# Expert routing in a four-layer kernel: expert 0's last chunk moved, counts by a stationary one-hot, weights kept in SBUF

### Which function is being tuned?

```python
# tokens: 2048 x 128, E = 8 experts, D_FF = 512
def _route(tokens, router_w):
    T = tokens.shape[0]
    capacity = int(math.ceil(T / E * 1.25))          # 320
    probs = jax.nn.softmax(tokens @ router_w.T, axis=-1)
    top1_idx, top1_prob = jnp.argmax(probs, axis=-1), jnp.max(probs, axis=-1)
    order = jnp.lexsort((-top1_prob, top1_idx))
    ...
    keep = jnp.zeros((T,), bool).at[order].set(pos_in_group < capacity)
    return jnp.where(keep, top1_idx, 0)              # dropped tokens go to expert 0

for e in range(E):
    h = jax.nn.relu(tokens @ W1[e] + b1[e])
    y = h @ W2[e] + b2[e]
    out = out + jnp.where((final_e == e)[:, None], y, 0.0)

x = x + attention(layernorm(x))
x = x + ffn(layernorm(x))
x = x + ssm(layernorm(x))
x = x + ffn(layernorm(x))
```

### What does the change do?

- The last chunk of expert 0 (four hidden and four output pieces) is issued behind expert 7, with buffers of its own for its result; its share of x is added there as well. Behind the comparisons stand twelve pieces as before, and between them two and not six (after comparison 9 and 21).
- The counts: the one-hot matrix, padded to 32 columns, is the stationary operand, and the comparison matrix moves, 512 columns at a time, so that the counts lie as 32 rows for each chunk. Behind each half VectorE copies them to SBUF and TensorE turns them back by matmuls with the identity.
- The weights of all eight experts are loaded once, before the first expert layer, and stay.
- The gathers of an expert are two transfers (256 rows and 64) and not three; the bias of an expert is added in two instructions and not three.

```diff
--- before.py
+++ after.py
@@ -52,6 +52,10 @@
 FC = FF // P
 CAP = -(-TOK * 5 // (E * 4))
 SLOTS = (E - 1) * CAP
+BLOCKS = [(0, 8, 2, 0), (8, 16, 3, 0)]
+BUSY = (9, 21)
+LAST = NCH - 1
+GR = 32
 CAPT = [(0, P), (P, P), (2 * P, CAP - 2 * P)]
 
 NS, TAPS = 16, 4
@@ -129,14 +133,16 @@
         on = sb("on", [P, NT, D])
 
         lg, ex, oh = sb("lg", [P, NT, E]), sb("ex", [P, NT, E]), sb("oh", [P, NT, E])
-        ohb = sb("ohb", [P, NT, E], BF16)
+        ohb = sb("ohb", [P, NT, GR], BF16)
         top, esum, prob, best, rnk, nz, slot = (sb(f"r_{n}", [P, NT]) for n in ("top", "esum", "prob", "best", "rnk", "nz", "slot"))
         at_zero = sb("r_at_zero", [P, NT])
         slot_i = sb("slot_i", [P, NT], I32)
         prow = ranking[:, 0:TOK]
         before = ranking[:, TOK:2 * TOK].bitcast(BF16).rearrange("p (b t) -> p b t", b=4)
-
-        w1, w2 = sb("w1", [D, 2, FF]), sb("w2", [P, 2, FC * D])
+        cntT = ranking[:, 2 * TOK:2 * TOK + CH]
+        y_last = ranking[:, 2 * TOK + CH:2 * TOK + 2 * CH].rearrange("p (t d) -> p t d", d=D)
+
+        w1, w2 = sb("w1", [D, E, FF]), sb("w2", [P, E, FC * D])
         hT = hidden[:, 0:2 * TOK].rearrange("p (b c t) -> p b c t", b=2, c=FC)
         y_sb = hidden[:, 2 * TOK:].rearrange("p (t d) -> p t d", d=D)
         onT = y_sb.rearrange("p (c t) d -> p c (t d)", c=NCH)
...
@@ -238,51 +245,34 @@
                 if 6 <= i < 12:
                     constants(3 * (i - 6), 3 * (i - 5))
 
+            def weights(e):
+                sp.dma_start(w1[:, e, :], a["W1"][e]).then_inc(w_in[min(e, 1)], 16)
+                sp.dma_start(w2[:, e, :].rearrange("p (c d) -> p c d", c=FC), a["W2"][e].rearrange("(c p) d -> p c d", p=P)).then_inc(w_in[min(e, 1)], 16)
+
+            weights(0)
             for f in range(2):
                 sp.dma_start(ex_in[f][0:SLOTS, :], a["empty"]).then_inc(zeroed[f], 16)
                 sp.dma_start(ex_out[f][0:TOK, :], a["zeros"]).then_inc(zeroed[f], 16)
+                if f == 0:
+                    for e in range(1, E):
+                        weights(e)
 
             def experts(f):
                 S = f_sems[f]
 
-                def weights1(e):
-
-                    if e == 2:
-                        sp.wait_ge(S["h0"], FC * NCH)
-                    elif e > 2:
-                        sp.wait_ge(S["h"], FC * (e - 2))
-                    sp.dma_start(w1[:, e % 2, :], a["W1"][e]).then_inc(w1_in[e % 2], 16)
-
-                def weights2(e):
-                    if e == 2:
-                        sp.wait_ge(S["y0"], NCH)
-                    elif e > 2:
-                        sp.wait_ge(S["y"], e - 2)
-                    sp.dma_start(w2[:, e % 2, :].rearrange("p (c d) -> p c d", c=FC), a["W2"][e].rearrange("(c p) d -> p c d", p=P)).then_inc(w2_in[e % 2], 16)
-
                 def tokens(e):
                     b = e % 3
-                    for j, (at, m) in enumerate(CAPT):
-                        sp.dma_start(xg[0:m, b, j, :], ex_in[f][CAP * (e - 1) + at:CAP * (e - 1) + at + m, :]).then_inc(S[f"g_in{b}"], 16)
-
-                if f == 1:
-                    sp.wait_ge(f_sems[0]["y"], E - 1)
-                for e in range(2):
-                    weights1(e)
-                    weights2(e)
+                    full, (at, m), first = len(CAPT) - 1, CAPT[-1], CAP * (e - 1)
+                    sp.dma_start(xg[:, b, 0:full, :], ex_in[f][first:first + at, :].rearrange("(j p) d -> p j d", p=P)).then_inc(S[f"g_in{b}"], 16)
+                    sp.dma_start(xg[0:m, b, full, :], ex_in[f][first + at:first + at + m, :]).then_inc(S[f"g_in{b}"], 16)
+
                 sp.wait_ge(S["scattered"], 16 * NT)
                 for e in range(1, 4):
                     tokens(e)
-                weights1(2)
-                weights2(2)
-                for e in range(1, E - 2):
-                    weights1(e + 2)
-                    if e + 3 < E:
-
-                        sp.wait_ge(S["gt"], e)
-                        sp.wait_ge(S["number"], e)
-                        tokens(e + 3)
-                    weights2(e + 2)
+                for e in range(4, E):
+                    sp.wait_ge(S["gt"], e - 3)
+                    sp.wait_ge(S["number"], e - 3)
+                    tokens(e)
 
                 sp.wait_ge(S["x0"], 1)
                 sp.wait_ge(S["yg_out0"], 16 * len(CAPT) * ((E - 1) // 2))
...
@@ -471,14 +463,15 @@
                 def relu0(i):
                     c, k = i // FC, i % FC
                     act.wait_ge(S["h0"], i + 1)
-                    nc.scalar.activation(hT[:, c % 2, k, :], bank[4 + k % 2], ACT.Relu, bias=b1[:, k:k + 1]).then_inc(S["r0"], 1)
+                    nc.scalar.activation(hT[:, c % 2 if c < LAST else 0, k, :], bank[4 + k % 2], ACT.Relu, bias=b1[:, k:k + 1]).then_inc(S["r0"], 1)
 
                 relu0(0)
                 for c in range(0, NCH, 2):
                     act.wait_ge(S["prow_t"], c + 1)
                     nc.scalar.copy(prow[:, CH * c:CH * (c + 1)], bank[c]).then_inc(S["prow"], 1)
-                for i in range(1, FC * NCH):
+                for i in range(1, FC * LAST):
                     relu0(i)
+
                 def gathered_T(e):
                     act.wait_ge(S["gt"], e)
                     nc.scalar.copy(xgT[:, e % 2, :], bank[e % 2][:, 0:CAP]).then_inc(S["gT"], 1)
@@ -491,6 +484,8 @@
                         nc.scalar.activation(hT[:, e % 2, k, 0:CAP], bank[2 + k][:, 0:CAP], ACT.Relu, bias=b1[:, FC * e + k:FC * e + k + 1]).then_inc(S["r"], 1)
                     if 1 < e < E - 1:
                         gathered_T(e + 1)
+                for i in range(FC * LAST, FC * NCH):
+                    relu0(i)
 
 
             step(nc.scalar.activation(a_neg[:], a_log[:], ACT.Exp))
...
@@ -690,8 +686,17 @@
                 def y0(c):
 
                     dve.wait_ge(S["y0"], c + 1)
-                    V.tensor_tensor(y_sb[:, TPC * c:TPC * (c + 1), :], bank[6 + c % 2].rearrange("p (t d) -> p t d", d=D),
+                    to, of = (y_sb[:, TPC * c:TPC * (c + 1), :], 6 + c % 2) if c < LAST else (y_last, 6)
+                    V.tensor_tensor(to, bank[of].rearrange("p (t d) -> p t d", d=D),
                                     b2[:, 0:D].unsqueeze(1).to_broadcast([P, TPC, D]), ALU.add).then_inc(S["ysb0"], 1)
+
+                def keep0(c):
+
+                    for t in range(TPC):
+                        i = TPC * c + t
+                        of = y_sb[:, i, :] if c < LAST else y_last[:, t, :]
+                        ins = V.scalar_tensor_tensor(x[:, i, :], of, at_zero[:, i:i + 1], x[:, i, :], ALU.mult, ALU.add)
+                    return ins
 
                 for c in range(1, NCH, 2):
                     dve.wait_ge(S["prow_t"], c + 1)
@@ -701,25 +706,34 @@
                 def compare(u):
 
                     n, t = u // NT, u % NT
-                    first = TPB * n
-                    own = min(max(t - first, 0), TPB) * P
-                    rest_at = own + (P if t // TPB == n else 0)
+                    first, last = BLOCKS[n][0:2]
+                    own = min(max(t - first, 0), last - first) * P
+                    rest_at = own + (P if first <= t < last else 0)
+                    wide = P * (last - first)
                     if u >= 4:
                         dve.wait_ge(S["count"], u - 3)
-                    mine, their = before[:, u % 4], prow[:, T * n:T * (n + 1)]
+                    mine, their = before[:, u % 4, 0:wide], prow[:, P * first:P * last]
                     if own > 0:
                         ins = V.tensor_scalar(mine[:, 0:own], their[:, 0:own], prob[:, t:t + 1], None, ALU.is_lt)
-                    if rest_at < T:
+                    if rest_at < wide:
                         ins = V.tensor_scalar(mine[:, rest_at:], their[:, rest_at:], prob[:, t:t + 1], None, ALU.is_le)
-                    if t // TPB == n:
+                    if rest_at > own:
                         ins = V.scalar_tensor_tensor(mine[:, own:rest_at], their[:, own:rest_at], prob[:, t:t + 1], earlier[:], ALU.subtract, ALU.is_lt)
                     ins.then_inc(S["before"], 1)
 
+                def evacuate(n):
+
+                    first, last, of, row = BLOCKS[n]
+                    rows = slice(GR * row, GR * (row + (last - first) // TPC))
+                    dve.wait_ge(S["count"], NT * (n + 1))
+                    V.tensor_copy(cntT[rows], bank[of][rows, :]).then_inc(S["count_v"], 1)
+
                 def places(n):
 
-                    h = slice(TPB * n, TPB * (n + 1))
-                    dve.wait_ge(S["count"], NT * (n + 1))
-                    step(V.tensor_tensor(ex[:, h], bank[2 + n][:, 0:TPB * E].rearrange("p (t e) -> p t e", e=E), oh[:, h], ALU.mult))
+                    first, last, of, _ = BLOCKS[n]
+                    h = slice(first, last)
+                    dve.wait_ge(S["count_T"], n + 1)
```

(139 more changed lines are left out.)

### What did one profiled run look like?

One profiled execution on the slowest core, in us unless ns is written; L12 is line 12 of the kernel. 1 busy time (PEld: TensorE's weight loads), 2 busy tenths in 40 slices (PEclk: granted clock), 3 DMA queues, 4 the chain that ended last, 5 costly groups with the idle time before them and its releaser, 6 DMA issues.

```text
span 437.8 us, 10337 instructions
## 1 busy us (share of the span) xinstructions
PE 329.2 (75%) x4342; PEld 241.3 (55%) x4342; DVE 226.4 (52%) x638; ACT 178.4 (41%) x369; POOL 122.0 (28%) x147
## 2 busy tenths in 40 slices
PE   0765798888867787689999960680697689999940
PEld 0433466666645584467868750320684467777840
DVE  5369877777711617994171114238717993231112
ACT  4461167666774453013263311656252013264300
POOL 7321100000040230066214463600200066224460
PEclk9898579999998957589999995596556589999995
DMA  8999500120039300011235416000000011244316
GB/s 208 173 204 202 117 5 5 32 58 9 5 107 312 89 0 0 2 32 43 68 100 166 125 59 201 0 0 0 0 1 1 1 38 38 76 150 145 116 36 195
DMA packets 36446, 34.17 MB, mean 78 GB/s; under 512 B 6208, under 2 KB 31344, under 8 KB 36240
## 3 DMA queue, kind: packets, MB, share of 16 engines
q1 hardware_dynamic: 34032, 29.10, 25.5%
q0 software_dynamic: 2368, 4.41, 3.1%
HBM read 21.62 MB, written 9.86 MB: 72 GB/s over the span
## 4 chain that ended last, share of the span: by engine, by line
PE 51%; DVE 28%; ACT 9%; DMA 4%; issue 3%; POOL 2%; SPq 2%; POOLq 0%; DVEq 0%
PE psum L1080 7%; PE psum L1060 6%; PE psum L925 5%; PE psum L1013 5%; DVE stacks L713 5%; DVE stacks L711 4%; PE psum L871 4%; PE psum L1004 4%; ACT split L442 3%; DVE negm L590 3%; PE psum L884 3%; PE psum L838 3%; ACT xn L401 3%; PE psum L852 2%; PE psum L827 2%
## 5 line engine op out<-in xcount | busy, mean ns | idle before, releaser
L442 ACT ACTIVATE split<-psum 128x384 f32<-128x384 f32 (+1 forms) x128 | 54.1, 474 | 35.6 <-PE psum L884 35.5
L590 DVE TENSOR_REDUCE negm<-psum 128x4 f32<-128x768 f32 (+1 forms) x64 | 56.4, 918 | 15.6 <-PE psum L884 15.5
L373 POOL DMA_INDIRECT ex_out<-yg,number x42 | 39.4, 939 | 63.3 <-DVE yg L767 54.1
L368 POOL DMA_INDIRECT ex_in<-xn,slot_i x32 | 33.7, 1053 | 75.8 <-DVE slot_i L730 67.3
L474 ACT ACTIVATE stacks<-psum,b 128x512 f32<-128x512 f32 x32 | 22.0, 687 | 69.4 <-PE psum L1004 69.4
L871 PE MATMUL psum<-band,eye 64*64 64x256 bf16 x448 | 36.2, 311 | 15.8 <-ACT split L442 8.6
L827 PE MATMUL psum<-ident,xn 128*128 128x128 f32 x64 | 17.2, 422 | 38.9 <-ACT xn L401 38.9
L884 PE MATMUL psum<-stacks 64*64 64x192 bf16 (+1 forms) x1024 | 45.1, 262 | 0.2 <-issue 0.2
L491 ACT ACTIVATE stacks<-psum,b 128x320 f32<-128x320 f32 x56 | 29.5, 527 | 34.2 <-PE psum L1060 33.8
L1080 PE MATMUL psum<-w,stacks 128*128 128x128 f32 (+1 forms) x336 | 42.6, 280 | 0.0
L401 ACT ACTIVATE xn<-x,ln_shift,ln_rstd 128x128 f32<-128x128 f32 x64 | 26.3, 483 | 39.7 <-DVE ln_shift L555 39.5
(11 more groups left out here) (146 smaller groups left out, 497.0 us busy)
## 6 DMA issues: line engine op xcount, KB each, us to landing
w<-in_W SPq DMA_DIRECT2D x32, 256.0 KB, 3.1
stacks<-split SPq DMA_DIRECT2D x24, 128.0 KB, 4.2
stacks<-split SPq DMA_DIRECT2D x12, 256.0 KB, 6.7
ex_in<-in_empty SPq DMA_DIRECT2D x2, 1128.8 KB, 9.4
stacks<-ex_out SPq DMA_DIRECT2D x8, 256.0 KB, 3.7
xg<-ex_in SPq DMA_DIRECT2D x28, 64.5 KB, 2.1
x<-in_x SPq DMA_DIRECT2D x4, 256.0 KB, 3.4
stacks<-in_zero_row SPq DMA_DIRECT2D x2, 512.0 KB, 7.8
```

The lines of the kernel that those rows point to most:

```text
L368: nc.gpsimd.indirect_dma_start(ex_in[f], bass.IndirectOffsetOnAxis(ap=slot_i[:, t:t + 1], axis=0), xn[:, t, :], None).then_inc(S["scattere ...
L373: nc.gpsimd.indirect_dma_start(ex_out[f], bass.IndirectOffsetOnAxis(ap=number[0:m, e, j:j + 1], axis=0), yg[0:m, e % 2, j, :], None).then_ ...
L442: nc.scalar.activation(prT[:, b % RING, c, 2 * r:2 * (r + 1), cols], got[:, :, cols], ACT.Exp).then_inc(exp_ok, 1)
L590: V.tensor_reduce(negm[:, (b // 2) % 2, b % 2, :, 2 * c:2 * (c + 1)], psum[:, 2 * (u % 2):2 * (u % 2) + 2, 0:2 * KEYS].rearrange("p r (g k ...
```

### How long did it take before?

| what | value |
|---|---|
| median of 3 runs (lowest to highest) | 442.4 us (441.84 to 442.94) |
| the profiled execution | 439.57 us |
| span in the trace | 437.8 us |
| mean granted TensorE clock | 0.834 |
| PE busy | 329.2 us (75%) |
| DVE busy | 226.4 us (52%) |
| ACT busy | 178.4 us (41%) |
| POOL busy | 122.0 us (28%) |
| chain that ended last | PE 51%, DVE 28%, ACT 9%, DMA 4%, issue 3%, POOL 2%, SPq 2% |

### What happened to the run time?

Change in run time: +2.5%.

The changed kernel takes 454.63 us (median of 4, 451.71 to 458.79), the kernel before 442.67 us beside it. The ratio is 1.0246, 95% interval 1.0188 to 1.0305: 11 to 12 us slower, where the forecast had 2.5. Ratios are estimates from fast runs alone and can differ by up to half a per cent from that of the medians: of the changed kernel's four runs the slow one (458.79 us) is left out, and the other three have a median of 454.06 us.

The account below looks back on a forecast made before the run. VectorE bounds the 32 comparisons, then TensorE alone up to expert 7, with the clock deciding: 442.4 + 0.4 + 0.4 - 0.5 + 2 x 1.1 = 444.9 us, range 441.0 to 448.5.

Parts of the forecast that it names:

- the price of resuming expert 0: From the comparisons to expert 0's remaining pieces: count copy, last counts and turning against TensorE's lateness, net about +0.2 us a layer.
- A credit of 2.6 us for TensorE being late at its last counts: End of the comparisons: TensorE no longer arrives 2.6 us late at its counts (360.65 to 363.25), set against the added work.
- Waits inside the comparisons: During the 32 comparisons: VectorE on the chain without a gap, TensorE filling in, so no waits were counted.
- The copy inside the loop: VectorE's comparison loop: grows by one count copy, 0.7 us, priced by a 128x512 operation.
- Counts, copy and turning: Between comparisons and expert 0's rest: last counts, second copy and turning, 2.1 us, with the turning 0.4 more at half clock.
- half clock when expert 0 resumes: Without filler pieces, some 4 us at half clock cost 2 us, turning 0.4; of 2.4 a layer, 1.1 taken; called decisive.
- the twelve pieces behind the comparisons stay twelve: Behind the counts: eight hidden-and-output pieces and four output pieces of expert 0 remain as before, 17.85 us again.
- The moved chunk ends the first layer later: Behind expert 7: moved chunk ends near 268.4 against 267.95, +0.4 us in the first layer, nothing in the second.
- a shorter bias and an earlier first gather: Expert bias and first gather: one instruction less and a shorter VectorE queue give back 0.5 us in all.
- The resident weights brought no gain: Expert weights kept resident: no wait on the chain goes away.
- These wide count matmuls did not hold the clock: Strongest opposing case: 512-column count matmuls keep the clock full and counts finish sooner, about 440.5 us; faster by over 0.3%: 0.17.

### Why was the prediction wrong?

The change slowed the kernel from 442.7 to 454.6 us (ratio 1.0246, 1.0188 to 1.0305). The prediction said 444.9 us, slower by 2.5, with a range up to 448.5. The direction was right, the size was not.

**The main cause is the new form of the counts.** Put alone into the kernel before, with everything else left, it took 451.4 us against 441.8, ratio 1.0259 (1.0190 to 1.0329), and there the clock was full when expert 0 resumed. Taken out of the changed kernel alone, it brought 454.6 us down to 447.5 and the ratio from 1.0246 to 1.0127 (1.0080 to 1.0174). And in the changed kernel with six pieces of expert 0 between the comparisons it made the difference between 444.7 us and 455.3. It adds three things to each expert layer: copies of the counts on VectorE, the turning on TensorE, and waits of VectorE for TensorE that were not there before. All of them stand between the comparisons and both expert 0 and the scatter.

**The step that failed was the price of resuming expert 0: forecast +0.2 us a layer beside the clock, measured +3.8.** In the second layer, from the first comparison to the end of the turning, the changed kernel took 32.8 us (343.94 to 376.74); before, from the first comparison to the end of the counts, it was 29.0 us (334.23 to 363.25). In the first layer it was 32.9 us against 29.2. Three errors of 1.8, 0.6 and 1.2 us make it up:

- *A credit of 2.6 us for TensorE being late at its last counts, where it was late by 0.8.* The prediction took the point where the chain passes from VectorE to TensorE, 360.65 us, for the end of the comparisons, and concluded that TensorE arrived 2.6 us late at its counts. The timeline of VectorE before shows two more comparisons end behind that point, the last of them in these two lines:

```profile
361.51 0.67 DVE L711 TENSOR_SCALAR stacks<-stacks,r_prob 128x896 bf16<-128x896 f32 x1
362.10 0.34 DVE L715 SCALAR_TENSOR_TENSOR stacks<-stacks,r_prob,earlier 128x128 bf16<-128x128 f32 x1
```

  They end at 362.44 us. TensorE was done only 0.8 us later; 1.8 us of the credit were nothing but comparisons hidden behind TensorE's work.
- *Waits inside the comparisons, forecast as none.* The comparison matrices go round four buffers, so VectorE can lead by four. At half clock one hidden piece of expert 0 (2.01 us) between two counts (0.61 and 0.56) uses that lead up, and a comparison waits 0.6 us. (The copy inside the loop, forecast at 0.7 us, took 0.6.)
- *Counts, copy and turning, forecast 2.1 us plus 0.4 at half clock, took 3.3*: 0.63 for the last counts, 0.69 for the copy, 1.89 for the turning, and the waits between them. Eight small matmuls in float32 cost 1.89 us at half clock and 1.0 to 1.1 us at full.

**The clock fell as forecast, but it does not decide the outcome, though the prediction had said that it would.** The forecast allowed 1.1 us a layer for half clock when expert 0 resumes, a little under half of the 2.4 us that it reckoned for a clock that falls. The grant was 0.50 there in both layers. The twelve pieces took 19.6 us in the first layer where they had taken 17.9, and 19.9 us in the second where they had taken 17.85, so 1.7 and 2.05 us. With the 3.7 and 3.8 us above, the way to expert 1 grew by 5.4 and 5.9 us in the two layers, where 1.3 was forecast. The Trainium skill says that the array is throttled by default and that activity releases it (TensorE: Matmul & The Clock Gate, What's actually happening); the trace agrees, as the grant fell to 0.50 within a sparse stretch (TensorE 48% busy from 368 to 373.4 us) and was back at 1.00 from 381 us on, behind the turning and some 4 us of expert 0. Seven matmuls added to hold it at 1.00 left the time at 453.6 us (ratio 1.0296, 1.0232 to 1.0359), with no difference that can be told from the changed kernel: they shortened the way to expert 1 by 1.8 and 2.4 us, and the stretch behind it grew by 2.4 and 1.5 us, with waits for gathered tokens and a slower last scatter.

**That the twelve pieces behind the comparisons stay twelve was right.** The four pieces that no longer run between the comparisons may cost a little. With the counts of before, putting them back took the kernel from 447.5 to 444.7 us, though the intervals of the two ratios overlap (1.0080 to 1.0174 and 1.0022 to 1.0094). It is no second main cause: with the new counts the same four pieces brought nothing (455.3 us), as expert 1 then waited 5 to 8 us for the gathered tokens and began at half clock.

**The moved chunk ends the first layer later, by 0.9 us, where 0.4 was forecast**, and in the second layer it costs 0.2 us at most, near the nothing that was forecast. The 0.5 us that the forecast took off for a shorter bias and an earlier first gather do not show: the adding of the bias takes 0.62 us for an expert where it took 0.69, and from expert 1 to the end the second layer takes 57.1 us where it took 56.9. What it frees ahead of expert 1 is not to be had: with the counts of before and six pieces, TensorE was ready for expert 1 and waited 5.1 us for scatter and gather. All of the change but its counts and its two-pieces schedule thus came to +0.6% (ratio 1.0058, 1.0022 to 1.0094), though 7 us a layer were taken off TensorE's path ahead of expert 1.

**The resident weights brought no gain, as forecast; that they cost nothing is not shown.** Loading those of experts 1 to 7 behind the first residual and not during attention left 454.4 us, so the time of the loads does not matter. No run put the two buffers back alone. The profiled execution of the changed kernel reaches the first expert layer 3.2 us later than that of before. Among six kernels with resident weights this point scatters by 3.7 us, but both kernels with two buffers reach it before all of them, and so its cause stays open. Whatever it is, the 0.6% above contains it.

By the ratios, the 2.5% of the change fall into 1.2 points for the counts, 0.7 for the four pieces moved out (measured with the counts of before) and 0.6 for the chunk behind expert 7 with the rest: about 5, 3 and 3 us. These shares hold only in this order. With six pieces between the comparisons the counts cost 2.6% in the kernel before and 2.4% in the changed one, since more waits then fall on VectorE: in the second layer of the kernel before with the new counts alone it waited 2.3 us inside the comparisons, in the changed kernel 0.6. The times behind the shares scatter by 3 to 6 us from run to run of one kernel, so those of 3 us are rough.

### What carries over to other kernels?

The point where the chain passes from one engine to another is not where the first engine ends: read that engine's own timeline before you credit the other with being late. A form of a product that needs a copy and a turning back costs these on the path, even where its matmuls are fewer; here 8 matmuls became 2 per comparison, and that alone cost the kernel 2.6%. And before work is moved off an engine's path, find the next bound behind it (here the scattered and gathered tokens, 2 us away), since a gap in front of dense work is paid twice, in waiting and in clock.

### What did the runs show of the hardware?

Two count matmuls of 128x512 in bfloat16 with 32 stationary columns each, written to different groups of 32 PSUM rows, run side by side. One of them took 0.38 to 0.63 us, 0.61 as a rule at a granted clock of 0.50, and a pair that stands alone at that clock takes 0.61 us as well. The lines of the changed kernel (the first has the shortest, the median and the longest in ns) are:

```profile
L1052 PE MATMUL psum<-stacks,ohb x128: 376/606/634, 175.0 to 373.5; 128*32 128x512 bf16 x128
373.46 0.61 PE L1052 MATMUL psum<-stacks,ohb 128*32 128x512 bf16 x2 [0.25 <-DVE stacks L721]
```

The Trainium skill states that tiles of the array operate independently (TensorEngine Tiling (Array Packing), Key Properties); these rows agree with it.

These wide count matmuls did not hold the clock: with pieces of expert 0 only behind comparisons 9 and 21 the grant swung between 1.00 and 0.50 within the comparisons (0.88 at 190 to 194 us, 0.50 at 194 to 198), and I had given them about even chances of holding it.
